# Recurrence with the sine product first, a last tile rotated by chunks, and the second stage's first rows treated as tile 16

**Profile.** How to read it: one execution, slowest core, us unless ns; L and a number is a source line. 1 busy time by engine, 2 the same in 40 slices (tenths; PEclk the granted TensorE clock), 3 DMA queues, 4 the chain that set the end, 5 groups by cost and what they waited for, 6 DMA issues and landing times.

```text
span 2805.1 us, 29564 instructions
## 1 busy us (share of the span) xinstructions
PE 2742.3 (98%) x11072; PEld 2046.3 (73%) x11072; DVE 1522.5 (54%) x1646; ACT 1297.0 (46%) x2072; POOL 222.3 (8%) x316
## 2 busy tenths in 40 slices
PE   6899999999999899999999999999999999999999
PEld 4466555666555557888888888888888888888887
DVE  6999999999999975242242233233323223224222
ACT  7878888878888633231332322322223223123132
POOL 0110000100000100010000100100101001001000
PEclk9999999999999999999999999999999999999999
DMA  3011211112110141110101100100010010011000
GB/s 129 16 46 60 74 45 45 45 45 81 53 45 31 66 143 58 57 35 3 49 12 34 46 16 34 46 16 34 16 46 34 1 61 34 1 57 34 5 16 16
DMA packets 59252, 117.99 MB, mean 42 GB/s; under 512 B 4102, under 2 KB 4230, under 8 KB 58888
## 3 DMA queue, kind: packets, MB, share of 16 engines
q1 hardware_dynamic: 59144, 116.51, 12.1%
HBM read 82.95 MB, written 33.55 MB: 42 GB/s over the span
## 4 chain that ended last, share of the span: by engine, by line
PE 63%; DVE 0%; issue 0%; ACT 0%; POOL 0%; POOLq 0%; DVEq 0%; ACTq 0%
PE psum L1273 12%; PE psum L1274 12%; PE psum L1275 12%; PE psum L1325 8%; PE psum L1327 8%; PE psum L1326 8%; PE psum L1267 1%; DVE w_lo L1470 0%; DVE rows L1521 0%; ACT w_hi L1378 0%; POOL y_sc L1240 0%; DVE y_bn L135 0%; DVE rows L1513 0%; DVE psum L1509 0%; ACT psum L1395 0%
## 5 line engine op out<-in xcount | busy, mean ns | idle before, releaser
L1486 DVE TENSOR_TENSOR hid_lo<-psum,hid_hi 128x512 fp32r<-128x512 f32 x256 | 177.1, 692 | 530.3 <-ACT hid_hi L1412 530.3
L1479 DVE SCALAR_TENSOR_TENSOR psum<-psum,b_s,xn 128x512 f32<-128x512 f32 x128 | 97.2, 759 | 631.5 <-PE psum L1275 630.2
L506 PE MATMUL psum<-wout,h 128*128 128x512 f32 x960 | 422.4, 595 | 5.2 <-DVE xt_lo L757 5.0
L1273 PE MATMUL psum<-xt_hi,sw_hi 128*128 128x512 f32 x1024 | 398.3, 389 | 0.0
L1274 PE MATMUL psum<-xt_lo,sw_hi 128*128 128x512 f32 x1024 | 398.3, 389 | 0.0
L1275 PE MATMUL psum<-xt_hi,sw_lo 128*128 128x512 f32 x1024 | 398.3, 389 | 0.0
L506 PEld LDWEIGHTS psum<-wout,h 128*128 128x128 f32 x960 | 181.6, 190 | 229.0 <-issue 220.0
L1412 ACT ACTIVATE hid_hi<-psum 128x512 fp32r<-128x512 f32 x256 | 153.3, 599 | 364.0 <-DVE psum L1479 359.8
L1386 ACT ACTIVATE xn<-psum,b_s 128x512 f32<-128x512 f32 x128 | 88.2, 689 | 423.9 <-PE psum L1275 423.8
L480 PE MATMUL psum<-xt_hi,w_hi 128*128 128x512 f32 x512 | 234.6, 458 | 12.6 <-DVE xt_lo L757 9.9
L1395 ACT ACTIVATE psum<-psum,b_r 128x512 f32<-128x512 f32 x128 | 84.7, 661 | 327.3 <-PE psum L1275 327.1
(11 more groups left out here) (171 smaller groups left out, 4691.0 us busy)
## 6 DMA issues: line engine op xcount, KB each, us to landing
rows<-in_x SPq DMA_DIRECT2D x32, 1024.0 KB, 5.5
stage<-in_w SPq DMA_DIRECT2D x72, 256.0 KB, 3.4
x_rows<-rows SPq DMA_DIRECT2D x16, 1024.0 KB, 4.3
rows<-x_rows SPq DMA_DIRECT2D x16, 1024.0 KB, 5.4
out_rows<-rows SPq DMA_DIRECT2D x15, 1024.0 KB, 4.2
stage<-in_sw SPq DMA_DIRECT2D x24, 256.0 KB, 3.3
b_ex<-in_b_r SPq DMA_DIRECT2D x9, 256.0 KB, 5.6
h<-in_w_in SPq DMA_DIRECT2D x1, 2048.0 KB, 10.1
```

The lines of the kernel that those rows point to most:

```text
L506: mm = pe.matmul(bank, h[:, k // KC, k % KC, j * P:(j + 1) * P], wout[:, k], start=(k == 0 and not bias_first), stop=(k == HC - 1 and bias ...
L1273: pe.matmul(bank, w_hi[:, kc, at], xt_hi[:, kc], start=(kc == 0), stop=False)
L1486: dve.tensor_tensor(hid_lo[:, k % 2], bank, hid_hi[:, k % 2].bitcast(F32), ALU.subtract).then_inc(hid_lo_done, 1)
```

**Starting point.**

| | us |
|---|---|
| time, median of 3 (lowest, highest) | 2807.77 (2804.84, 2808.44) |
| the profiled execution's own time | 2806.85 |
| its span | 2805.1 |
| PE busy (share of the span) | 2742.3 (98%) |
| DVE busy | 1522.5 (54%) |
| ACT busy | 1297.0 (46%) |
| POOL busy | 222.3 (8%) |

**Reference program.**

```python
# first sublayer, on the normalised rows
xh = x @ w_in + b_in                                  # 512 -> 1024, real and imaginary halves
gate_x = sigmoid(block_diag(xh, w_gx)); gate_a = sigmoid(block_diag(xh, w_ga))
log_a  = -8.0 * gate_a * softplus(a_real); angle = a_imag * gate_a
a  = exp(complex(log_a, angle))
xc = gate_x * complex(xh[..., :512], xh[..., 512:]) * sqrt(max(1 - exp(2*log_a), 1e-6))
h[t] = a[t] * h[t-1] + xc[t]                          # along the 2048 rows of a sequence
y  = concat(h.real, h.imag) @ w_out + b_out
# second sublayer, on the normalised rows: row i goes to experts (11 i) % 8 and (11 i + 7919) % 8
out = (silu(x@sw1+sb1) * (x@sw3+sb3) @ sw2 + sb2 + mean over 2 experts of gelu(x@w1+b1)@w2+b2) / 2
```

**Modification.**

- `rotate_products`: gain*sin is followed at once by xh*(gain*sin); gain*cos comes after it. In every tile.
- The column kept for the next tile (`carry`) is made behind the copy `xt_low` of tile t+2, not before it.
- The second stage's first rows become "tile 16": loaded into `x_in` before the store of tile 13 is waited for, measured and normalised on ACT in tile 14's step, transposed on PE behind the fourteenth product of tile 15, copied on ACT there and on DVE (`ffn_xt_low`) at the end of tile 14's step. The product of tile 14 with `w_out` waits for these copies as that of any other tile does. The statistics on DVE, the scaling on POOL and the transposes and copies at the seam are gone.
- `recur_last`: the rotation forward, the scans and the rotation back go by chunks of 128 channels: two chunks' forward rotation, then scans and back rotation of chunk 0, the four `y_add` of tile 14, chunk 1, then for chunks 2 and 3 all of it one after the other. Before, all was rotated forward whole, the `y_add` came first, and scans ran one chunk ahead.

```diff
--- before.py
+++ after.py
@@ -351,11 +352,11 @@
                     step(2 * i + (1 + u))
             step_in(NT - 3)
             step(NT - 3)
-            step(NT - 2)
 
             sp_.wait_ge(xn_done, G * NT)
             sp_.wait_ge(x1_stored, 16 * (NT // 2))
             sp_.dma_start(x_in, ffn_rows(d["x1"], 0, 0)).then_inc(shared.x1_loaded[0], 16)
+            step(NT - 2)
             for k in range(KC):
                 sp_.dma_start(shared.stage[:, k], d["w1"].rearrange("e (k p) n -> e k p n", p=P)[0, k]).then_inc(
                     shared.piece_loaded[k], 16)
...
@@ -414,7 +415,7 @@
             scale_first_x(1)
 
             def step(t):
-                if not (isinstance(t, int) and t >= NT - 2):
+                if not last(t):
                     scale_x(t + 2)
                 if not first(t):
                     scale_y(t - 1)
...
@@ -427,15 +428,6 @@
             step(NT - 2)
             step(LAST)
 
-            pool.wait_ge(shared.x_stats, G)
-            pool.wait_ge(xn_done, G * NT)
-            scales(x_mv[:], x_sc[:], shared.x_small, 0, shared.x_small)
-            pool.wait_ge(shared.x_small, 4)
-            pool.wait_ge(transposed, G * NT)
-            for j in range(G):
-                pool.tensor_scalar(xn[:, j], x_in[:, j], x_sc[:, 0, j:j + 1], x_sc[:, 1, j:j + 1],
-                                   ALU.mult, ALU.add).then_inc(shared.xn_done, 1)
-
         @block.tensor
         def _(pe):
             def transposes(t):
...
@@ -487,12 +488,16 @@
                                   start=True, stop=True).then_inc(gate_mm_done, 1)
                     if r == TRANSPOSES_AFTER and not last(t):
                         transposes(t + 1)
+                    elif r == TRANSPOSES_AFTER:
+                        ffn_transposes()
 
             def out_project(t, js=range(G)):
                 for j in js:
                     if not (isinstance(t, int) and t > LAST - 2):
 
                         pe.wait_ge(xt_lo_done, G * (t + 2) + j + 1)
+                    else:
+                        pe.wait_ge(shared.xt_lo_done, j + 1)
                     if j == 0:
 
                         pe.wait_ge(h_done, 2 * t + 1)
...
@@ -533,15 +538,6 @@
             step(LAST)
 
             pe.wait_ge(tanh_done, 2 * HC * NT)
-            for j in range(G):
-                pe.wait_ge(shared.xn_done, j + 1)
-                if FFN_BANKS[j] >= OUT0:
-                    pe.wait_ge(x1_ready, G * (LAST - 1) + FFN_BANKS[j] - OUT0 + 1)
-                for c in range(KC):
-                    mm = pe.transpose(psum[:, FFN_BANKS[j], c * P:(c + 1) * P], xn[:, j, c * P:(c + 1) * P],
-                                      ident[:])
-                mm.then_inc(shared.transposed, 1)
-
             pe.wait_ge(x1_ready, G * LAST)
             for j in range(G):
                 pe.matmul(out_bank(LAST, j), ones_row[:], bout[:], start=True, stop=False)
...
@@ -558,6 +554,7 @@
         def _(act):
             def normalise(t):
 
+                done = shared.xn_done if beyond(t) else xn_done
                 for j in range(G):
                     if isinstance(t, int) and t < 2:
                         act.wait_ge(x_small, 4 * t + 4)
...
@@ -589,9 +586,20 @@
                                    psum[:, OUT0 + j, :].rearrange("p (c q) -> p c q", c=KC),
                                    ACT.Copy).then_inc(xt_hi_done, 1)
 
+            def ffn_xt_high():
+                for j in range(G):
+                    act.wait_ge(shared.transposed, j + 1)
+                    act.wait_ge(win_done, HC * NT)
+                    act.activation(xt_hi[:, :, j * P:(j + 1) * P],
+                                   psum[:, OUT0 + j, :].rearrange("p (c q) -> p c q", c=KC),
+                                   ACT.Copy).then_inc(shared.xt_hi_done, 1)
+
             def x_statistics(t):
 
-                act.wait_ge(xin_loaded, 16 * (t + 1))
+                if beyond(t):
+                    act.wait_ge(shared.x1_loaded[0], 16)
+                else:
+                    act.wait_ge(xin_loaded, 16 * (t + 1))
                 act.wait_ge(transposed, G * t)
                 act.wait_ge(xn_done, G * t)
                 act.wait_ge(x_small, 2 * t + 4)
...
@@ -633,7 +641,9 @@
                                    bias=b_gate[0:64, n:n + 1], scale=0.5).then_inc(tanh_done, 1)
                     act.activation(tanh_a[to, n // 2], bank[64:128], ACT.Tanh,
                                    bias=b_gate[64:128, n:n + 1], scale=0.5).then_inc(tanh_done, 1)
-                    if r == TRANSPOSES_AFTER and not last(t) and not first(t):
+                    if r == TRANSPOSES_AFTER and last(t):
+                        ffn_xt_high()
+                    elif r == TRANSPOSES_AFTER and not first(t):
                         xt_high(t + 1, range(G))
                     if n % 2 == 1:
                         exps(t, n // 2)
...
@@ -728,12 +738,6 @@
             for k in range(KC):
                 act.wait_ge(shared.piece_loaded[k], 16)
                 act.activation(w1_hi[:, 0, k], shared.stage[:, k], ACT.Copy).then_inc(shared.piece_hi_done, 1)
-            act.wait_ge(xt_lo_done, G * NT)
-            for j in range(G):
-                act.wait_ge(shared.transposed, j + 1)
-                act.activation(xt_hi[:, :, j * P:(j + 1) * P],
-                               psum[:, FFN_BANKS[j], :].rearrange("p (c q) -> p c q", c=KC),
-                               ACT.Copy).then_inc(shared.xt_hi_done, 1)
             y_squares(LAST)
 
         @block.vector
...
@@ -877,16 +881,23 @@
             def halves(pair):
                 return pair[:].rearrange("p a c t -> p a (c t)")
 
-            def rotate_products(t):
+            def gain_sin(t):
 
                 dve.wait_ge(gain_done, t + 1)
                 dve.wait_ge(sin_done, len(PARTS) * (t + 1))
                 dve.tensor_tensor(turns[:], gain[:], sin[:], ALU.mult).then_inc(gsin_done, 1)
+                dve.wait_ge(gsin_done, t + 1)
+                wait(dve, h_done, 2 * t)
+
+            def gain_cos(t):
+
                 dve.wait_ge(cos_done, t + 1)
                 dve.tensor_tensor(frac[:], gain[:], cos[:], ALU.mult).then_inc(gcos_done, 1)
-                dve.wait_ge(gsin_done, t + 1)
-                wait(dve, h_done, 2 * t)
+
+            def rotate_products(t):
+
                 dve.tensor_tensor(halves(cross), halves(xh), both(turns), ALU.mult).then_inc(cross_done, 1)
+                gain_cos(t)
                 dve.wait_ge(gcos_done, t + 1)
                 dve.wait_ge(cross_done, t + 1)
                 dve.tensor_tensor(halves(xh), halves(xh), both(frac), ALU.mult).then_inc(fwd_mul_done, 1)
...
@@ -918,43 +929,44 @@
                 dve.wait_ge(back_mul_done, t + 1)
                 dve.tensor_tensor(h[:, 0], h[:, 0], cross[:, 1], ALU.subtract).then_inc(h_done, 1)
                 dve.tensor_tensor(h[:, 1], h[:, 1], cross[:, 0], ALU.add).then_inc(h_done, 1)
+
+            def keep_last(t):
+
                 dve.wait_ge(h_done, 2 * (t + 1))
                 at = slice(t + 1, t + 2) if isinstance(t, int) else bass.ds(t + 1, 1)
                 dve.tensor_scalar(carry[:], h[:, :, :, T - 1], keep[:, at], None, ALU.mult).then_inc(carry_done, 1)
 
-            def ffn_statistics():
-
-                dve.wait_ge(shared.x1_loaded[0], 16)
-                dve.wait_ge(x_stats, G * 2)
-                dve.wait_ge(xn_done, G * NT)
+            def ffn_xt_low():
                 for j in range(G):
-                    dve.bn_stats(x_bn[:, j], x_in[:, j]).then_inc(shared.x_bn_done, 1)
-                for j in range(G):
-                    dve.wait_ge(shared.x_bn_done, j + 1)
-                    dve.bn_aggr(x_mv[:, j], x_bn[:, j]).then_inc(shared.x_stats, 1)
+                    dve.wait_ge(shared.xt_hi_done, j + 1)
+                    at = slice(j * P, (j + 1) * P)
+                    dve.tensor_tensor(xt_lo[:, :, at], psum[:, OUT0 + j, :].rearrange("p (c q) -> p c q", c=KC),
+                                      xt_hi[:, :, at].bitcast(F32), ALU.subtract).then_inc(shared.xt_lo_done, 1)
 
             def recur_last():
 
                 t = LAST
-                for j in range(G):
-                    y_add(t - 1, j)
-                dve.wait_ge(out_done, G * t)
-                dve.wait_ge(carry_done, t + 1)
-                dve.wait_ge(mag_done, KC * (t + 1))
-                dve.wait_ge(fwd_done, 2 * (t + 1))
+
+                def pair(plane, c):
+                    return plane[:, c:c + 1, :].to_broadcast([P, 2, T])
+
+                def rotate(c):
+                    dve.tensor_tensor(cross[:, :, c], xh[:, :, c], pair(turns, c), ALU.mult).then_inc(cross_done, 1)
+
+                def forward(c):
+                    dve.wait_ge(cross_done, t + c + 1)
+                    dve.tensor_tensor(xh[:, :, c], xh[:, :, c], pair(frac, c), ALU.mult).then_inc(fwd_mul_done, 1)
+                    dve.wait_ge(fwd_mul_done, t + c + 1)
```

(71 more changed lines are left out.)

**Effect.** The kernel needs nearly the same time, 0.36% less.

| | before | after |
|---|---|---|
| time, median (lowest, highest), us | 2807.11 (2804.22, 2808.44), 6 runs | 2797.07 (2795.27, 2798.17), 6 runs |
| ratio to before, 95% interval | | 0.9964 (0.9954 to 0.9974) |
| span of the profiled execution | 2805.1 | 2795.7 |
| PE busy | 2742.3 | 2737.0 |
| DVE busy | 1522.5 | 1520.8 |

A forecast was written before the change was run, and what follows sets the result against it. The prediction took PE as the loop's bound, with DVE almost level. It summed 3 us from the loop and 3 from the seam, less about 0.7 for tile 14's wait for copies: 5.3 us, giving 2802.5 us, range 2799 to 2807.

The forecast's parts named there:

- PE is the bound and waits only 5.0 us in the loop: First stage's loop: PE bounds, DVE almost level; PE idles only 5.0 us before its output product, waiting for xt_lo.
- PE can return at most those 5 us, and 3 were counted: First stage's loop: cosine product behind the sine product removes DVE's wait; PE's gain capped at 5 us, counted as 3.
- The moved transposes cost 1.8 us, and waiting for the copies 0.7: Tile 14's product: transposes moved ahead push its end from 970.2 to about 972; waiting for new copies costs about 0.7 us.
- the loop's term: First stage's loop: 3 us less from the new product order, out of at most 5 us of PE waits.
- the cost of the move: Tile 14's product: transposes moved ahead of it push its end from 970.2 to about 972.
- The seam gives 3 us, as DVE then ends last and not PE: Seam to second stage: DVE ends last at about 1017, PE's products at 1015; second stage begins about 3 us sooner.
- Rotating by chunks turns PE's idle time into later waits: Last tile at the seam: PE's 9.36 us of idle time mostly becomes later waits for DVE's chunks.
- The danger that was named: Seam: lower clock makes last products take 14 instead of 7 us, ScalarE's work delays DVE 2 to 3; then 2809 us.

**Why the prediction was wrong: the way was right, the loop's part was mis-sized.**

**The main cause.** Nearly the whole of the 10.0 us comes from the new order of products in the loop, not from the seam. With only that order and the late kept column put into the kernel before, it took 2795.75 us, 11.4 us less than 2807.18; with only the seam's part it took 2804.59, 2.6 us less. The change as a whole took 2797.07. The late kept column was not measured by itself.

In what follows, times "on the common zero" are counted from the start of tile 0's gain product on DVE.

**PE is the bound and waits only 5.0 us in the loop.** True as a reading of the profile: the matmuls by `w_out` (the output product) show 5.0 us of idle time ended by xt_lo, the copy that DVE makes of the next transposed x tile. After the change they show 0.1 us.

**PE can return at most those 5 us, and 3 were counted.** This is the step that failed. With the new order alone DVE was 5.2 us ahead by tile 14, and tile 14's product on PE ended 6.4 us sooner (901.4 instead of 907.8 us on the common zero). The long wait of 2.45 us, behind tile 0, was followed by 16 matmuls in 8.82 us where they take 7.13 otherwise: the granted clock was 0.61 on average from 110 to 114 us, and 0.50, the lower of its two levels (1.2 instead of 2.4 GHz), in the first three of these. With ten matmuls that nobody reads in that same wait the product began no sooner, the clock stayed at 1.00 and tile 2 came 1.69 us sooner. So a bound on the gain by the sum of PE's waits is too low by what the matmuls behind a wait lose: here 5.0 + 1.7 = 6.7 us was to be had. The Trainium skill, "TensorE: Matmul & The Clock Gate", section "HAM oscillation — how this bites in real kernels", describes a kernel whose matmul bursts start at the lower clock behind each wait for a DMA, and counts that as a cost of its own beside the wait. The trace agrees, with 1.7 us lost behind a wait of 2.45.

Of the loop's gain, 3.5 us come from tile 0, shown with the new order in tile 0 alone (tile 2 and tile 14 both 3.5 us sooner, 2803.34 us). A further 1.7 us by tile 14 come from the small waits of the later tiles: DVE runs level with PE, and without its wait for the cosine, 0.3 us in the hardware loops' tiles and 1.5 outside them, PE's small waits for it went too.

**The moved transposes cost 1.8 us, and waiting for the copies 0.7.** This 2.5 us was near the truth. Against the new order alone, the whole change ends tile 14's product 1.9 us later (903.3 against 901.4 us on the common zero); against the kernel before, the seam's part alone ends it 2.8 us later (910.6 against 907.8). Of this the wait for the copies is none in the changed kernel and 0.33 us where the loop's old order was kept. In all, tile 14's product ended 4.4 us sooner than before, where the terms of the prediction give 0.5: 3.4 us of the difference are the loop's term (6.4 instead of 3) and 0.6 the cost of the move. These 3.9 of the 4.7 us by which the forecast fell short lie ahead of the seam.

**The seam gives 3 us, as DVE then ends last and not PE.** The mechanism was right. The time from the end of tile 14's product to the second stage fell from 50.5 to 45.0 us, and DVE's centring of w2 ended at 1010.65, 0.5 us ahead of the second stage's first matmul, where before PE's last product ended at 1019.2 and DVE's work at 1016.4. The prediction had 45.6 us.

**Yet the seam's part adds nothing to the loop's.** Without it the kernel took 2795.75 us and with it 2797.07; the intervals of the ratios overlap (0.9947 to 0.9975, 0.9954 to 0.9974), so the timing does not show that it costs something; it shows no gain either. The traces show three reasons. ACT's copies of the second stage's first rows (2.07 us) stand in the step ahead of tile 15, DVE waits 1.28 us for ACT behind them, and tile 15 begins 1.4 us later than without them. The new order alone already shortened the way from tile 15 to the first chunk of h by 1.5 us, as it removed the last tile's wait for the cosine. And since DVE ends last, PE waits 2.46 us for the second stage instead of 1.54, and starts it at the lower clock: from its first matmul to the ninth product of the shared expert on DVE 140.67 us instead of 139.06. So on the common zero the seam's part gains 0.8 us where the second stage begins (948.28 against 949.05) and is 0.8 us behind at the ninth product (1088.95 against 1088.11).

**Rotating by chunks turns PE's idle time into later waits.** It did: 9.13 us of idle time ahead of the last tile's product stayed, 1.72 and 2.46 came behind it. With the old last tile put back into the changed kernel, the second stage began 0.7 us later on the common zero but at the full clock, and the one execution took 2797.25 us, within 0.2 us of the changed kernel.

**The danger that was named**, a last product at the lower clock and a tile 14 held up by ScalarE's added work, came in small. In the changed kernel the last product took 7.13 us behind a wait of 1.72; where PE waited 2.93 us for that chunk it took 8.83. That costs 1.7 us, not the 7 that were feared. The added work of ScalarE cost the 1.4 us at tile 15 named above, where 2 to 3 were feared.

Open stays how much of the seam's shift is chance. At a later wait of 2.0 us, some 95 us into the second stage, the clock fell in three of the eight profiles (the kernel before, the same with matmuls in tile 0's wait, and the same with the new order in tile 0 alone) and not in the others, each time for 1.6 us. The profile of the new order alone has neither this fall nor one at the start of the stage, so 1.6 of its 11.4 us may be luck. In the two profiles of before and after this evens out: both have one such fall, at different places. The seam of the kernel before is not quite steady either. From the end of tile 14's product to the second stage it took 50.5 and 50.6 us in two profiles, and 48.4 in a third (with matmuls in tile 0's wait), where the clock came back sooner behind the long wait; against that one the change's seam is 3.4 us shorter and not 5.5. The Trainium skill, "TensorE: Matmul & The Clock Gate", section "What's actually happening", says that the activity monitor runs free of the kernel, so the number of slow matmuls varies between runs of one kernel; the runs here can't prove that for this wait.

**What to carry to other kernels.**

When two engines run level and the bound one shows small waits, a product that is ready put ahead of one that must be waited for can give the waits back in full (here 5.0 us fell to 0.1), and one early wait in a pipeline can be carried to its end: what tile 0 won, 3.5 us, was still 3.5 at tile 14. Price a wait of TensorE as its length plus what the matmuls behind it lose to the lower clock, and read that from the row behind the wait (8.82 against 7.13 us). Before rebuilding a seam, find what the cheap reordering alone gives there: both shorten the same path, so their gains (11.4 and 2.6 us) do not add, and both together gave 10.0.

**What the runs showed of the hardware beyond what was expected.**

Waits of TensorE of 1.19, 1.54, 1.72 and 2.06 us left the clock at its upper level in these profiles, waits of 2.29, 2.45, 2.46 and 2.93 us were followed by the lower one, and one of 2.0 us was in three of eight. Each such short fall cost 1.6 to 1.7 us, not much less than the wait itself. After the long wait of over 9 us at the seam, the time until the clock came back differed by several us between profiles: in the kernel before it came back at 993.6 us, and in the one with matmuls in tile 0's wait, whose seam is the same code, at about 987, which made the 64 matmuls of the last product 2.2 us shorter (27.73 instead of 29.98 us). So one profile of a seam can differ from the next by this much with no change in the program there.
